# A scan layer reordered: row groups outside, states inside, with the turn ends joined

### What does this kernel compute?

```python
h = layernorm(x) * (1 + scale) + shift; h = h[:, perm]
xm, z = split(h @ W_in)                      # 1024 inner channels each
xm = silu(causal_conv4(xm) + conv_b)
dtr, Bm, Cm = split(xm @ W_xp, [64, 80])
dt = softplus(dtr @ W_dt + b_dt);  A = -exp(A_log)     # A: 1024 x 16 states
for t in range(T):
    hst = hst * exp(dt[t][:, None] * A) + (dt[t] * xm[t])[:, None] * B[t][None, :]
    y[t] = hst @ C[t]
y = (y + xm * D) * silu(z)
out = x + gate * (y @ W_out)[:, inv_perm]
```

### Which lines change?

Units are now numbered through the whole layer, U = 0..255: in each half-turn one row group goes through all 16 states, then the other. `acc` is held as two separate groups. The last unit of a turn is summed in the first steps of the next one, and only the last four units of the whole layer have all four tiles summed by VectorE. The sums of a unit come one step later than before (`LAG`), and each half's y, start values and dt are handled at its own steps (`Y_AT`, `INIT_AT`, `DT_AT`), so only four rows of dt are made before the first scan. The second half's dt of the first sequence is added by GpSimd. dt * xm is written over xm in a ring of three slots, and `dt` is held once instead of twice. The decays always use three banks; the bank set free makes three work banks, which the output projection shares too. B is broadcast once for each unit, 256 loads where there were 128, in a ring of four. At the very end only four rows of y are turned and gated, and three output tiles have had their first four row groups accumulated already. The output additions of a sequence reach into the second turn after it. In the branch for longer chunks, which is not run here, only names change.

```diff
 RING = 4
-BLOCKS = STATE * KI
-HALVES = BLOCKS // 4
+UNITS = 2 * STATE
+BLOCKS = 4 * UNITS
 W_IN_RING = 4
+B_RING = 4
 SCALED_RING = 2
-DVE_TILES = CT - 1
-SHARED = HALVES - RING
-SUMS = DVE_TILES * SHARED + CT * (HALVES - SHARED)
-FOUR_BANKS = 60
-assert FOUR_BANKS % 3 == 0 and (BLOCKS - FOUR_BANKS) % 4 == 0
-
-
...
-
-
-
-FRONT = work_order(("h", KD), ("xm", KI), ("xd", 1), ("C", 1), ("dt", KI))
-PREPARE = (("h", KD), ("xm", KI), ("z", 1), ("xd", 1), ("z", 2), ("C", 1), ("dt", 4), ("z", 2), ("dt", 4), ("z", 3))
-FIRST_TURN = work_order(("init", KI), *PREPARE)
-TURN = work_order(*[("y", 1), ("init", 1)] * KI, *PREPARE)
-LAST_TURN = work_order(*[("y", 1), ("init", 1)] * KI, ("z", KI))
-END = work_order(("y", KI))
-
...
+DVE_TILES = 3
+LAG = 1
+SLOTS = 3
+DIRECT = BATCH * UNITS - 4
+
+
+DT_AT = (86, 87, 91, 92, 0, 1, 5, 6)
+Y_AT = (105, 107, 111, 113, 9, 13, 17, 20)
+INIT_AT = (106, 108, 112, 114, 10, 14, 18, 21)
+H_AT = (15, 19, 22, 23)
+OUT_AT = (24, 36, 45, 54)
+XM_AT = (30, 33, 42, 51, 60, 63, 66, 69)
+XD_AT = 78
+C_AT = 88
+Z_AT = (72, 75, 84, 93, 96, 99, 115, 118)
+
+LAST_OUT_AT = (24, 30, 36, 42)
+LAST_Z_AT = (48, 51, 54, 57, 60, 63, 66, 69)
+LAST_Y_AT = (76, 78, 80, 82, 9, 13, 17, 20)
+LAST_OUT_HALF_AT = (96, 102, 108)
+
+ROWS_SPLIT = ((0, 1), (2,), (3,))
+ROW_GROUPS_SPLIT = ((0, 1), (2,), (3,), (4, 5), (6,), (7,))
+
+
+def out_at(b):
+    return LAST_OUT_AT if b == BATCH - 1 else OUT_AT
+
+
+def z_at(b):
+    return LAST_Z_AT if b == BATCH - 1 else Z_AT
+
+
+def y_at(b):
+    return LAST_Y_AT if b == BATCH - 1 else Y_AT
+
+
...
+def tiles_of(U):
+    return DVE_TILES if U < DIRECT else CT
+
+
+def sums_before(U):
+
+    return DVE_TILES * U + (CT - DVE_TILES) * max(U - DIRECT, 0)
...
-        xm = sb("xm", [P, KI, CHUNK])
+        slots = sb("slots", [P, SLOTS, 4, CHUNK])
         zs = sb("zs", [P, KI, CHUNK])
-        dt = sb("dt", [P, 2, KI, CHUNK])
-        u = sb("u", [P, KI, CHUNK])
-        acc = sb("acc", [P, CT, INNER])
+        dt = sb("dt", [P, 2, 4, CHUNK])
+        acc = sb("acc", [P, 2, CT, 512])
         hs = sb("hs", [P, RING, 4, CHUNK])
-        b_wide = sb("b_wide", [P, 2, CHUNK])
+        b_wide = sb("b_wide", [P, B_RING, CHUNK])
         c_t = sb("c_t", [P, 2, CT, STATE])
-        scaled = sb("scaled", [P, SCALED_RING, 512])
+        scaled = sb("scaled", [P, SCALED_RING, CT - DVE_TILES, 512])
...
-        state_banks, out_bank, work_banks = banks[0:2], banks[2], banks[6:8]
+        state_banks, decay_banks, work_banks = banks[0:2], banks[3:6], [banks[6], banks[7], banks[2]]
...
-        def decay_bank(k):
-
-            return banks[3 + k % 3] if k < FOUR_BANKS else banks[2 + (k - FOUR_BANKS) % 4]
...
+            def states_turned(U, t):
+
                 if t == 0:
-                    need(pe, scanned, BLOCKS * it + 4 * (q + 1))
-
-                if t == 0:
-                    need(pe, summed, sums_before(it, q) - (0 if 0 < q <= SHARED else 1))
-                elif t == 1 and 0 < q <= SHARED:
-                    need(pe, state_scaled, SHARED * it + q)
-                else:
-                    need(pe, summed, sums_before(it, q) + t - 1)
-                for j in range(4):
-                    last = nc.tensor.transpose(state_banks[n % len(state_banks)][:, j * P:(j + 1) * P], hs[:, q % RING, j, t * P:(t + 1) * P], ident[:, :])
-                last.then_inc(turned, 1)
-
-            def y_turned_apart(it, place, j):
-                need(pe, summed, SUMS * (it + 1))
+                    need(pe, scanned, 4 * (U + 1))
+                if t >= 2:
+                    need(pe, *state_read(U, t - 2))
+                elif U > 0:
+                    need(pe, *state_read(U - 1, t + 2))
+                states_to(state_banks[t % 2], U % RING, t)
...
+            def y_turned(place, j):
+                U = UNITS * place.it + STATE * (j // 4 + 1)
+                need(pe, summed, sums_before(U))
+                need(pe, *pooled(U))
                 out = claimed(pe, place, "y", j)
-                for t in range(CT):
-                    last = nc.tensor.transpose(out[:, t * P:(t + 1) * P], acc[:, t, j * P:(j + 1) * P], ident[:, :])
-                last.then_inc(fills(place, "y", j), 1)
-
-            def y_turned(it, place, j):
-                need(pe, summed, CT * HALVES * it + CT * HALVES)
+                sums_turned(out, j).then_inc(fills(place, "y", j), 1)
...
+            def decays(N):
+
+                U, j = N // 4, N % 4
+                H, s = U // STATE, U % STATE
+                if N % (4 * STATE) == 0:
+                    need(act, dt_ready, H + 1)
+
+                need(act, scanned, N - 2)
+                nc.scalar.activation(decay_banks[N % 3][:, :], dt[:, H % 2, j, :], ACT.Exp,
+                                     scale=g.decay[:, 4 * (H % 2) + j, s:s + 1]).then_inc(da_ready, 1)
...
+            def dt_x(H):
+                place, jg = PLACES[H // 2], H % 2
+                need(pool, dt_ready, H + 1)
+                need(pool, xm_ready, 2 * (H + 1))
+
+                for j in range(4 * jg, 4 * jg + 4)[-place.ring:]:
+                    need(pool, *filled_by(place, "init", j))
+                part = x_group(place, jg)
+                nc.gpsimd.tensor_tensor(part, dt[:, jg, :, :], part, ALU.mult).then_inc(u_ready, 1)
...
+            def pool_state(U):
+
+                need(pool, state_scaled, (CT - DVE_TILES) * (U + 1))
+                need(pool, *pooled(U))
+                nc.gpsimd.dma_start(acc[:, U // STATE % 2, DVE_TILES:, :], scaled[:, U % SCALED_RING, :, :], accum_op=ALU.add).then_inc(state_pooled, DMA)
...
+            def add_states(U, t):
+
+                b, jg, s = U // UNITS, U // STATE % 2, U % STATE
+                if s == 0:
+                    need(dve, *read_by(PLACES[b], "init", 4 * jg + 3))
                 else:
-                    need(dve, summed, sums_before(it, q - 2) + min(t, tiles_of(q - 2) - 1) + 1)
+                    need(dve, summed, sums_before(U - 1) + min(t, tiles_of(U - 1) - 1) + 1)
                 if t >= DVE_TILES:
-                    need(dve, state_pooled[jg], DMA * SHARED // 2 * (it + 1))
-                need(dve, turned, CT * HALVES * it + CT * q + t + 1)
-                part = acc[:, t, jg * 512:(jg + 1) * 512]
-                nc.vector.scalar_tensor_tensor(part, state_banks[(CT * q + t) % len(state_banks)][:, :], c_t[:, par, t, s:s + 1], part, ALU.mult, ALU.add).then_inc(summed, 1)
-
-            def gate_y(it, place, j):
-
-                need(dve, zs_ready, 2 * it + j // 4 + 1)
+                    need(dve, *pooled(DIRECT))
+                need(dve, turned, CT * U + t + 1)
+                add_state(acc[:, jg, t, :], t, c_t[:, b % 2, t, s:s + 1])
+
+            def added_at(U, step):
+
+                lag = LAG if U < DIRECT else 0
+                return (step - lag,) if U >= 0 and 0 <= step - lag < tiles_of(U) else ()
...
+            def turn(b):
+                place, prev, more = PLACES[b], b > 0, b < BATCH - 1
+                before, after = PLACES[b - 1] if prev else None, PLACES[b + 1] if more else None
+                for n in range(BLOCKS):
+                    N, U = BLOCKS * b + n, UNITS * b + n // 4 - 1
+                    scan(N)
+                    for t in added_at(U, n % 4):
+                        add_states(U, t)
+                    for j, at in enumerate((111, 113, 117, 119, 15, 19, 23, 26) if more else (82, 84, 86, 88, 15, 19, 23, 26)):
+                        if n == at and (j < 4 or prev):
+                            gate_y(place if j < 4 else before, j)
+                    if prev:
+                        for t in range(CT):
+                            if n == out_at(b)[t] + 11:
+                                gate_out_of(b - 1, t)
                     if more:
-                        if q == 2:
-                            modulate(b + 1)
+                        if n == 10:
                             rows_moments(nc, g, b + 1, passed)
-                        if q == 3:
+                        if n == 13:
                             rows_shift(nc, g, b + 1)
-                for t in range(CT):
-                    add_states_apart(b, par, place, HALVES - 1, t)
+                        for m, at in enumerate((38, 41, 50, 59, 68, 71, 74, 77)):
+                            if n == at:
+                                tap(after, m, 1)
+                            if n == at + 1:
+                                tap(after, m, 2)
+                                tap(after, m, 3)
...
+                        tap(PLACES[0], m, back)
+                finish_dt(PLACES[0], 0)
+                for b in range(BATCH):
+                    turn(b)
+                for t in range(CT):
+                    add_states(UNITS * BATCH - 1, t)
+                b = BATCH - 1
+                need(dve, zs_ready, 2 * BATCH)
+                for j in range(4):
+                    dve.wait_ge(end_turned, j + 1)
```

(144 more changed lines are left out.)

819 lines of the change are left out of this document (444 added, 375 removed).

### What did one profiled run look like?

One profiled execution on the slowest core, in us unless ns is written; L12 is line 12 of the kernel. 1 busy time (PEld: TensorE's weight loads), 2 busy tenths in 40 slices (PEclk: granted clock), 3 DMA queues, 4 the chain that ended last, 5 costly groups with the idle time before them and its releaser, 6 DMA issues.

```text
span 3431.8 us, 32982 instructions
## 1 busy us (share of the span) xinstructions
PE 2870.9 (84%) x11066; PEld 1600.0 (47%) x11066; DVE 2457.3 (72%) x3184; ACT 1598.1 (47%) x2252; POOL 1818.9 (53%) x771
## 2 busy tenths in 40 slices
PE   7999999999999987677887887887887887877765
PEld 3545454554545443345445445445445444444442
DVE  3444444444444244999999999999999999999992
ACT  1122122222212215576576676676675675675550
POOL 0121111112111111779689689689689689688791
PEclk9999999999999997887997987987987988988887
DMA  5002020110202222332354354353353353353362
GB/s 189 7 25 80 0 79 24 55 55 24 79 0 80 74 81 72 65 74 68 68 120 99 75 118 93 77 118 92 77 120 89 77 126 86 81 128 87 87 135 62
DMA packets 193879, 270.05 MB, mean 79 GB/s; under 512 B 16877, under 2 KB 82545, under 8 KB 193738
## 3 DMA queue, kind: packets, MB, share of 16 engines
q1 hardware_dynamic: 146152, 183.53, 16.8%
q0 software_dynamic: 44032, 83.91, 14.3%
q10 hardware_dynamic: 3554, 0.88, 0.2%
HBM read 167.32 MB, written 42.22 MB: 61 GB/s over the span
## 4 chain that ended last, share of the span: by engine, by line
DVE 23%; PE 15%; issue 11%; POOL 8%; ACT 4%; DMA 1%; DVEq 0%; POOLq 0%; ACTq 0%
DVE hs L1639 13%; DVE acc L1680 7%; PE bank L1209 5%; PE bank L1152 4%; POOL hs L1516 3%; PE bank L1235 3%; POOL dt L1498 1%; DVE xm L1607 1%; PE bank L1182 1%; ACT bank L1394 1%; PE bank L1176 1%; POOL acc L1535 1%; POOL fin L1526 1%; POOL u L1506 1%; PE bank L1216 1%
## 5 line engine op out<-in xcount | busy, mean ns | idle before, releaser
L1516 POOL TENSOR_TENSOR hs<-u,b_wide 128x2048 f32<-128x2048 f32 x256 | 1280.8, 5026 | 75.4 <-DVE u L1631 75.2
L1639 DVE TENSOR_TENSOR_SCAN hs<-bank,hs 128x512 f32<-128x512 f32 x1024 | 1226.4, 1209 | 23.6 <-ACT bank L1394 15.6
L1209 PE MATMUL bank<-ident,hs 128*128 128x128 f32 x4096 | 751.4, 319 | 351.2 <-DVE hs L1639 228.9
L1394 ACT ACTIVATE bank<-dt,decay 128x512 f32<-128x512 f32 x1024 | 697.8, 689 | 623.2 <-DVE hs L1639 617.6
L1209 PEld LDWEIGHTS bank<-ident,hs 128*128 128x128 f32 x4096 | 561.2, 163 | 888.6 <-DVE hs L1639 397.1
L1680 DVE SCALAR_TENSOR_TENSOR acc<-bank,c_t,acc 128x512 f32<-128x512 f32 x800 | 583.0, 729 | 91.4 <-PE bank L1209 80.7
L1152 PE MATMUL bank<-h_t,w_in 128*128 128x512 f32 x1024 | 546.9, 622 | 8.8 <-ACT h_t L1325 4.4
L1535 POOL DMA_DIRECT2D acc<-scaled x224 | 254.4, 1136 | 314.8 <-ACT scaled L1401 313.7
L1235 PE MATMUL bank<-w_y,zs 128*128 128x512 f32 x512 | 261.3, 601 | 3.5 <-DVE fin L1697 2.5
L726 POOL TENSOR_TENSOR y_rs<-y_var,mhalf 128x8 f32<-128x8 f32 x8 | 16.0, 2004 | 440.4 <-DVE y_var L200 440.4
L585 PE MATMUL bank<-z_t,w_k 128*128 128x512 f32 x512 | 221.8, 594 | 5.9 <-ACT z_t L682 5.9
(11 more groups left out here) (154 smaller groups left out, 3086.6 us busy)
## 6 DMA issues: line engine op xcount, KB each, us to landing
acc<-scaled POOLq DMA_DIRECT2D x224, 256.0 KB, 4.0
w_in<-in_L_cond_W_in SPq DMA_DIRECT2D x128, 256.0 KB, 3.8
b_wide<-b_rows SPq DMA_DIRECT2D x128, 256.0 KB, 3.7
z<-in_x SPq DMA_DIRECT2D x8, 2048.0 KB, 8.3
res<-in_x SPq DMA_DIRECT2D x8, 2048.0 KB, 8.6
x_rows<-res SPq DMA_DIRECT2D x7, 2048.0 KB, 7.4
fin<-x_rows SPq DMA_DIRECT2D x56, 256.0 KB, 2.7
out<-fin SPq DMA_DIRECT2D x56, 256.0 KB
```

Source lines behind the costliest of these rows:

```text
L1209: last = nc.tensor.transpose(state_banks[n % len(state_banks)][:, j * P:(j + 1) * P], hs[:, q % RING, j, t * P:(t + 1) * P], ident[:, :])
L1394: nc.scalar.activation(decay_bank(k)[:, :], dt[:, par, j, :], ACT.Exp, scale=g.decay[:, j, s:s + 1]).then_inc(da_ready, 1)
L1516: nc.gpsimd.tensor_tensor(hs[:, q % RING, :, :], u[:, 4 * half:4 * half + 4, :], b_wide[:, s % 2, :].unsqueeze(1).to_broadcast([P, 4, CHUNK]),
L1639: nc.vector.tensor_tensor_scan(block, decay_bank(k)[:, :], block, 0.0, ALU.mult, ALU.add).then_inc(scanned, 1)
```

### What were the times without the change?

| what | value |
|---|---|
| time, median of 3 | 3429.93 us (3427.78 to 3430.2) |
| the profiled execution | 3433.88 us, its span 3431.8 us |
| mean granted TensorE clock | 0.902 |
| PE busy | 2870.9 us, 84% |
| VectorE (DVE) busy | 2457.3 us, 72% |
| ScalarE (ACT) busy | 1598.1 us, 47% |
| GpSimd (POOL) busy | 1818.9 us, 53% |
| scans (L1639, DVE) | 1024 of 1209 ns, 1226.4 us |
| transposes of states (L1209, PE) | 4096 of 319 ns, 751.4 us |
| input products (L1516, POOL) | 256 of 5026 ns, 1280.8 us |

### Faster or slower?

The kernel now needs 2.3% less time.

The changed kernel takes 3348.14 us (median, 3346.66 to 3349.9) where the kernel before, with one more run, took 3428.86 us: 80.7 us less, ratio 0.9767, 95% interval 0.975 to 0.9784. The profiled execution took 3346.66 us, its span is 3344.9 us.

A forecast was written before the change was run, and what follows sets the result against it. The prediction took VectorE to bound layer 1. Its terms, 18 + 60 + 9 + 7 = 94 us off 3430, gave 3336 us, range 3295 to 3385.

The forecast's parts named there:

- 28 sums fewer: VectorE in layer 1: units with all four sums fall from 32 to 4, 20 us of work, some 18 after overlap.
- Idle time halved in seven turns: VectorE in layer 1: 17 us of idle time become about 8.5 in each of seven turns, 60 us saved.
- three decay banks and ScalarE's bursts: Layer 1's decays: three banks instead of four leave less room for ScalarE's bursts, but stay off the path; no size given.
- The front: Before the first scan: half of dt is made instead of all of it, 9 us saved.
- The end: After the scans: four rows of y fewer save 2 us, twelve matmuls fewer 5 us, together 7 us.
- More broadcasts and GpSimd's extra work: Layer 1: 128 more broadcasts and GpSimd's extra dt work, claimed to be off the path; no size given.
- The way to a slower end: TensorE longer at its lower clock, VectorE losing about 150 us in all: about 3486 us; chance of slower 0.06.
- One step of lag hides most transposes: VectorE's 78.1 us of waits before its sums: lag hides most transposes; part of the 60 us idle-time saving.

### Why was the prediction right, and where its terms were off?

The prediction was 3336 us with a range of 3295 to 3385; the kernel takes 3348.1 us. Direction, bound and range were right. Of a forecast 94 us the change gave 81. That the total is so near is in part luck: the idle time was forecast too large by 18 us and a loss of 15 us in VectorE's own work was not foreseen, while the front and the end were forecast too small by 6 and 10 us.

**The main cause.** VectorE bounds layer 1, and it stands idle less: its waits for TensorE's transposes ahead of its sums fell from 80.7 to 27.4 us. The largest part shown is the lag, by which a unit's sums come one scan later. With the sums (and ScalarE's scaling of tile 3) made one step earlier again, the kernel took 3397.6 us, 49.5 us more, and these waits were back at 79.6 us. With the drained turn ends put back, it took 3384.6 us, 36.4 us more. These amounts are not to be added, since both act on the same waits, and the second is more than joining the ends gained: VectorE stood idle 7.5 us in the seven drained ends of the kernel before, and 21.6 us in those of this run.

**What the change is worth without the lag.** With lag and packed projections both taken back the kernel took 3400.4 us, 28 us under that of before, and most of that is the front and the end: its first to last scan lasted 1992.0 us (1348.3 to 3340.3) against 1996.2. So all the rest together (the new order, the joined ends, 28 sums fewer, one decay bank for one work bank, the new places of the other work) gave 4 us between the scans. The gains in it were eaten up: the waits for decays were 36.6 us against 15.6, and the variance and shift of each turn took 18.2 us in all against 6.0. What the new order, row groups outside and states inside, costs or gives by itself was not isolated.

**28 sums fewer, forecast 18 us.** Right by the traces: the sums went from 800 to 772 and from 583.0 to 560.0 us. With the 28 put back, on top of the drained turn ends, the kernel took 24.8 us more, but that run also waited 34.0 us for GpSimd's last transfers of a turn, where the kernel before waited 5.7 us, and 23.4 us less for transposes, so it does not confirm the term by itself.

**Idle time halved in seven turns, forecast 60 us.** This is the term that was mis-sized: it measured 41.6 us. From the first to the last scan the idle time fell from 121.5 to 79.9 us, or from 15.2 to 10.0 us a turn, where the forecast had 17 and 8.5; the one turn that it was read from had more idle time than the mean. The mechanism was right, and its own wait fell by 53.3 us. What failed is the clause that three decay banks and ScalarE's bursts stay off the path: the scans' waits for decays rose from 15.6 to 47.1 us. (The kernel before had its fourth bank only for the last 68 of a turn's 128 decays.) The kernel before had shown such a wait: of the 1.7 us of idle time that the forecast read as part of the drained turn end, 1.45 were a scan's wait for a decay, behind a silu with its two table loads. With four decay banks and two work banks these waits fell to 13.9 us, but the waits for transposes rose from 27.4 to 65.8 us and the kernel took 3359.2 us. Of these 11 us only 2.7 lie between the first and the last scan: there the third work bank just about pays for the lost decay bank, and leaves ScalarE as a new wait.

**An unforeseen loss.** The variance operation (128x4 elements) took 16.0 us in seven instead of 1.2 us; this is work that VectorE was busy with, and why its busy time between the scans fell by 12.4 us only. With it and the shift moved off VectorE the kernel took 3338.1 us, 10.0 us less. The change moved it to a place where GpSimd is in the middle of a multiplication; in the kernel before GpSimd stood waiting for this very result.

**The front, forecast 9 us.** It gave 15.1 us. The 4.58 us that the forecast read as two additions of dt are one addition and one product dt * xm; of each, one of 2.29 us is gone, so the amount was right. The waits for dt fell from 30.4 to 17.4 us; 4.7 us of waiting for GpSimd's first multiplication are new.

**The end, forecast 7 us.** It gave 17.3 us. The last projection was read wrongly: 7.12 us stand beside 16 records, and these are one tile of eight matmuls, not sixteen matmuls. The twelve that were removed are worth 12 x 0.89 = 10.7 us, not 5, and the stops between tiles for one bank went too: from first matmul to the last tile read, 31.8 us became 18.3 (3369.42 to 3401.25, 3296.31 to 3314.57). The four rows of y fewer gave 3.6 us, where 2 were forecast: from the last sum's end to the first matmul, 8.0 us became 4.4.

**More broadcasts and GpSimd's extra work, forecast off the path.** Right but for the 4.7 us at the front: the scans' waits for GpSimd fell from 8.1 to 4.7 us in all, and no wait of VectorE's names the broadcasts.

**The way to a slower end.** The forecast feared more time at TensorE's lower clock. It did not come: the mean granted clock rose from 0.902 to 0.915. Of 1600 to 3160 us, cut in steps of 5 us, the kernel before spent 405 us under a clock of 0.75 and the changed one 320 us. VectorE's waits for transposes fell both inside these steps, from 53.8 to 16.3 us, and outside them, from 12.6 to 1.9 us, so the clock alone does not account for the fall. With sums and scaling made one step earlier again, 400 us lay under 0.75; whether the clock rose because the waits fell or helped them to fall, the runs do not separate.

**"One step of lag hides most transposes"** was right here, but is no rule. In the kernel before, the lag alone took the time to 3421.7 us, 6.9 us less: its transposes' waits fell by 20.6 us, and 11.0 us came back as waits for GpSimd, which had the transfer of tile 3 ahead of its next multiplication. And the placement of the projections matters only with it: with one matmul at each step they cost 27.5 us with the lag and 2.8 us without. Of the 27.5 us, 19.2 are waits for an output tile that ends too late for the step at which VectorE reads it. So the lag is worth 49.5 us with packed projections and 24.7 us with spread ones. Of the 24.8 us between them, 15.5 are this wait, which the spread kernel has with the lag (34.7 us) more than without it (19.2 us); the rest was not isolated.

### What carries over to other kernels?

When a bounding engine consumes what a slower helper makes from its own output, put one more of its own operations between the two, and move every operation that frees the helper's buffers (here the scaling on ScalarE) to the step that fits; a half-moved lag cost 34 us more than none. Give a scarce bank to the wait that is largest, and look for the wait that takes its place: here decays, 31.5 us. Before a mean is taken from one turn, compare it with the mean of all: here 17 us of idle time against 15.2. Count what one record of the profile is before a duration is divided by it.

### What did the runs show of the hardware?

A VectorE operation of four elements in a partition can take as long as the rest of a GpSimd multiplication that runs beside it. Of seven variances in the changed kernel, six took 2.05 to 2.91 us and ended 0.03 to 0.04 us after GpSimd's multiplication; the seventh, with no multiplication beside it, took 0.17 us. The kernel before had it in small: its seven shifts took 0.68 us each, and all ended 0.03 us after a multiplication. When the waits of the loop shifted, the hold went over to the neighbour: with drained turn ends the variance took 3.6 us in seven and the shift (two inputs in SBUF) 16.8 us, against 16.0 and 4.7 us in the changed kernel.

The Trainium skill, page "SBUF — State Buffer", section "Who interferes with whom", says that VectorE and GpSimd share one pair of SBUF ports under an exclusive lock, which VectorE's `tensor_scalar` can need when it runs in a 2-port mode, as can any of its instructions with two SBUF inputs beside a GpSimd one that reads SBUF. The trace agrees: the variance is a `tensor_scalar` and the shift has two inputs in SBUF, and the sums and scans, which take one input from a PSUM bank, kept their 725 and 1208 ns. That the variance ran in a 2-port mode no run shows by itself.
